# Adding the negated row maxima to the attention scores on TensorE, in every second unit

## The edit

Even units stay as they were. In odd units VectorE writes negated maxima and does no subtraction. TensorE adds them to the same score bank with a float32 matmul: the identity is the stationary operand, and the eight maxima a row, each repeated 64 times, are the 512 moving columns. ScalarE's exponential reads the bank in PSUM and writes the SBUF buffer. The even bank is free again after the subtraction, the odd one after the exponential.

```diff
             def scores(i, u):
...
-                free(pe, "diff_ready", CH * i + u - 1)
+                if u % 2:
+                    free(pe, "prob_ready", CH * i + u - 1)
+                else:
+                    free(pe, "diff_ready", (CH * i + u) // 2)
...
+            def shift(i, u):
+
+                pe.wait_ge(sm["low_ready"], (CH * i + u) // 2 + 1)
+                mm(s_ps[1][:, :], cs["ident"][:, :], smax[:, 1, :].unsqueeze(2).to_broadcast([P, 2 * R, TOK]),
+                   start=False, stop=True, skip_group_check=True).then_inc(sm["shifted"], 1)
...
                     for i, v in behind(u - TURN_LAG, prev, cur):
                         turn_probs(i, v)
+                    if u % 2:
+                        for i, v in behind(u, prev, cur):
+                            shift(i, v)
                     for step in side.get(u, []):
...
             def exps(i, u):
-                act.wait_ge(sm["diff_ready"], CH * i + u + 1)
-                a(prob[:, u % RING, :], prob[:, u % RING, :], ACT.Exp).then_inc(sm["prob_ready"], 1)
+                if u % 2:
+                    act.wait_ge(sm["shifted"], (CH * i + u) // 2 + 1)
+                    free(act, "tr_done", CH * i + u - RING + 1)
+                    a(prob[:, u % RING, :], s_ps[1][:, :], ACT.Exp).then_inc(sm["prob_ready"], 1)
+                else:
+                    act.wait_ge(sm["diff_ready"], (CH * i + u) // 2 + 1)
+                    a(prob[:, u % RING, :], prob[:, u % RING, :], ACT.Exp).then_inc(sm["prob_ready"], 1)
...
             def find_max(i, u):
...
-                st.did(v_.tensor_reduce(smax[:, u % 2, :], seg, AX.X, ALU.max))
+                if u % 2:
+                    v_.tensor_reduce(smax[:, 1, :], seg, AX.X, ALU.max, negate=True).then_inc(sm["low_ready"], 1)
+                    return None
+                st.did(v_.tensor_reduce(smax[:, 0, :], seg, AX.X, ALU.max))
                 return st.n
 
             def less_max(i, u, found):
 
+                if u % 2:
+                    return
```

More of the change, by code:

```diff
@@ L336, in build @@
             rec_ready quo_ready atan_ready arg_ready trig_ready g_ready p_done p_ready y_done x2_ready
-            s_done diff_ready prob_ready tr_done probT_ready pv_done even_ready au_ready att_ready att_done
+            s_done diff_ready low_ready shifted prob_ready tr_done probT_ready pv_done even_ready au_ready att_ready att_done
             out_ready out_stored mid_in conv_in""".split()
@@ L1290, in find_max @@
                 seg = s_ps[u % 2][:, :].rearrange("p (a j) -> p a j", j=TOK)
-                st.did(v_.tensor_reduce(smax[:, u % 2, :], seg, AX.X, ALU.max))
+                if u % 2:
+                    v_.tensor_reduce(smax[:, 1, :], seg, AX.X, ALU.max, negate=True).then_inc(sm["low_ready"], 1)
+                    return None
+                st.did(v_.tensor_reduce(smax[:, 0, :], seg, AX.X, ALU.max))
                 return st.n
             def less_max(i, u, found):
+                if u % 2:
+                    return
                 dve.wait_ge(sm["dve_step"], found)
-                b = u % 2
+                b = 0
                 seg = s_ps[b][:, :].rearrange("p (a j) -> p a j", j=TOK)
```

## What the kernel has to compute

```python
sim = jnp.einsum('bhic,bhjc->bhij', q * hc ** (-0.5), k) + pos_emb
attn = jax.nn.softmax(sim, axis=-1)      # exp(sim - rowmax) / sum
out = jnp.einsum('bhij,bhjc->bhic', attn, v)
```

## Baseline

| | |
|---|---|
| Time, median of 3 | 235.58 us (235.06 to 235.87) |
| Span of the profiled execution, slowest core | 232.7 us |
| TensorE (PE) busy | 204.7 us, 88% |
| VectorE (DVE) busy | 188.4 us, 81% |
| ScalarE (ACT) busy | 159.3 us, 68% |
| Chain that ended last | PE 40%, DVE 21%, ACT 15%, issue 9% |
| Mean granted TensorE clock, eight cores | 0.966 to 0.991 |

### Profiler output for the unedited kernel

One profiled execution on the slowest core, in us unless ns is written; L12 is line 12 of the kernel. 1 busy time (PEld: TensorE's weight loads), 2 busy tenths in 40 slices (PEclk: granted clock), 3 DMA queues, 4 the chain that ended last, 5 costly groups with the idle time before them and its releaser, 6 DMA issues.

```text
span 232.7 us, 5721 instructions; the slowest of 8 cores (230.3 to 232.7 us)
## 1 busy us (share of the span) xinstructions
PE 204.7 (88%) x2187; PEld 155.2 (67%) x2187; DVE 188.4 (81%) x367; ACT 159.3 (68%) x287; POOL 102.3 (44%) x164
## 2 busy tenths in 40 slices
PE   6469599577999999999999998989999899999881
PEld 1335366265866878878768777777877767878650
DVE  1035496889698999999989999999788999898872
ACT  2246735458879699998664899957769988867500
POOL 0000051887944772797092437980953380620000
PEclk9999999995899999999999999999999999999998
DMA  4995047994699950041799230408993000003003
GB/s 66 211 305 86 21 113 274 180 231 56 230 237 218 210 94 3 11 128 72 210 232 225 89 40 3 135 10 251 237 221 104 3 1 0 3 13 82 3 0 90
DMA packets 24763, 27.33 MB, mean 117 GB/s; under 512 B 14048, under 2 KB 19552, under 8 KB 24736
## 3 DMA queue, kind: packets, MB, share of 16 engines
q1 hardware_dynamic: 24128, 26.51, 47.3%
q10 hardware_dynamic: 608, 0.46, 0.8%
HBM read 17.78 MB, written 9.18 MB: 116 GB/s over the span
## 4 chain that ended last, share of the span: by engine, by line
PE 40%; DVE 21%; ACT 15%; issue 9%; POOL 2%; ACTq 1%; DMA 1%; DVEq 0%; POOLq 0%
PE t_ps L666 8%; PE s_ps L655 7%; PE o_ps L677 4%; DVE smax L1291 4%; DVE prob L1300 4%; ACT probT L903 3%; PE s_ps L658 3%; PE a_ps L594 3%; PE a_ps L701 2%; ACT prob L897 2%; DVE qk_blocks L1234 2%; PE a_ps L633 2%; DVE att_r L1323 2%; PE a_ps L555 2%; ACT L897 2%
## 5 line engine op out<-in xcount | busy, mean ns | idle before, releaser
L897 ACT ACTIVATE prob<-prob 128x512 f32<-128x512 f32 x64 | 40.3, 630 | 20.1 <-DVE prob L1300 19.6
L1291 DVE TENSOR_REDUCE smax<-s_ps 128x8 f32<-128x512 f32 x64 | 43.4, 678 | 4.5 <-PE s_ps L658 4.4
L903 ACT ACTIVATE probT<-t_ps 128x512 f32<-128x512 f32 x64 | 37.8, 590 | 11.8 <-PE t_ps L666 11.3
L1300 DVE TENSOR_TENSOR prob<-s_ps,smax 128x512 f32<-128x512 f32 x64 | 44.0, 688 | 1.9
L655 PE MATMUL s_ps<-c_ident,c_middle 128*128 128x128 f32 x256 | 42.1, 288 | 3.4 <-DVE prob L1300 3.2
L666 PE MATMUL t_ps<-c_ident,prob 128*128 128x128 f32 x256 | 39.8, 278 | 3.8 <-ACT probT L903 3.8
L655 PEld LDWEIGHTS s_ps<-c_ident,c_middle 128*128 128x128 f32 x256 | 28.6, 146 | 12.9 <-issue 7.4
L666 PEld LDWEIGHTS t_ps<-c_ident,prob 128*128 128x128 f32 x256 | 27.3, 143 | 6.2 <-issue 4.9
L677 PE MATMUL o_ps<-probT,v_op 128*32 128x128 f32 x512 | 27.2, 286 | 0.0
L658 PE MATMUL s_ps<-qk_op 96*128 96x128 bf16 x256 | 25.2, 221 | 0.0
L658 PEld LDWEIGHTS s_ps<-qk_op 96*128 96x128 bf16 x256 | 20.2, 99 | 0.8
(11 more groups left out here) (152 smaller groups left out, 405.7 us busy)
## 6 DMA issues: line engine op xcount, KB each, us to landing
qk_op<-qk_rows SPq DMA_DIRECT2D x24, 256.0 KB, 9.3
qk_rows<-qk_blocks SPq DMA_DIRECT2D x9, 512.0 KB, 3.4
qk_op<-qk_rows SPq DMA_DIRECT2D x6, 512.0 KB, 8.4
out<-out_sb SPq DMA_DIRECT2D x8, 256.0 KB, 7.6
xin<-x SPq DMA_DIRECT2D x6, 256.0 KB, 9.6
qk_op<-qk_rows SPq DMA_DIRECT2D x8, 192.0 KB, 6.5
qk_rows<-qk_blocks SPq DMA_DIRECT2D x3, 384.0 KB, 5.5
c_last<-in_last SPq DMA_DIRECT2D x1, 913.0 KB, 15.0
```

Of the source, the lines that this page charges most:

```text
L897: a(prob[:, u % RING, :], prob[:, u % RING, :], ACT.Exp).then_inc(sm["prob_ready"], 1)
L903: a(probT[:, u % 2, :], t_ps[:, :], ACT.Copy).then_inc(sm["probT_ready"], 1)
L1291: st.did(v_.tensor_reduce(smax[:, u % 2, :], seg, AX.X, ALU.max))
L1300: v_.tensor_tensor(prob[:, u % RING, :].rearrange("p (a j) -> p a j", j=TOK), seg, smax[:, b, :].unsqueeze(2).to_broadcast([P, 2 * R, TOK] ...
```

## Forecast, written ahead of the run

The prediction took TensorE to bound the kernel for most of the turns and summed 235.6 + 29 (work) + 6 (waits) - 9 (filled gaps) - 6 (VectorE's relief) = 255.6 us; it expected 255.5 us, range 246 to 263 us.

## Timing with the edit

Slower: a run takes 14.1% more time than it did.

The changed kernel takes 268.24 us (267.5 to 269.44), against 235.53 us for the kernel before in the same runs. The ratio is 1.141, with a 95% interval of 1.136 to 1.145: it is 32.7 us slower. The granted clock of the eight cores is 0.967 to 0.991, as before.

What follows compares the result with a forecast made beforehand.

Steps and rivals of the forecast that it cites:

- TensorE bounds the middle of the kernel: Largest part of the turns: TensorE bounds, and between 90 and 105 us, where VectorE leads, it is busy 14.58 of 15 us.
- The price of a shift: TensorE in odd units: 32 float32 matmuls of 512 columns, 0.90 us each, add 29 us in all.
- 9 us of the new work fill gaps: Stretches where VectorE or ScalarE leads: some 9 us of TensorE's new work fills real gaps, taken off the time.
- VectorE's relief gives 6 us: Stretches VectorE leads: losing 32 subtractions, 22.0 us of VectorE work, shortens them by a further 6 us.
- New waits cost 6 us: TensorE before the next odd unit's scores: waiting for the exponential on the odd bank, 16 x 0.4 = 6 us.
- the light odd step: TensorE between shift and next odd scores: only 0.36 us of weighing against 0.63 us of exponential, idle 0.3 to 0.5 us.

## Review

### Why the direction was right and the time too low

The forecast was 255.5 us, with a range of 246 to 263 us; the changed kernel took 268.24 us, 32.7 us more than before. The main cause is the float32 matmul of 512 columns put on the engine that was already full. With that work alone added to the kernel before, and no new wait, the time rose by 19.5 us (236.22 to 255.73 us), which is 60% of the loss. The other 13 us come with the new waits: 6.5 us when the odd bank is also held through the exponential (and VectorE has its 22 us less), and 6.7 us more when the maxima go through TensorE's program order. The forecast's terms on top of the time before were +29 for the work, -9 for filled gaps, -6 for the relief and +6 for waits; the runs gave about +27.5, -8, 0 and +13. The relief and the waits are the two that were wrong.

- **TensorE bounds the middle of the kernel.** Right. Even in the stretch where VectorE led the chain, TensorE was busy 14.58 of 15 us, and with the work alone added it was busy 149.22 of the 150 us from 60 to 210 us. In the changed kernel it has 64% of the chain.
- **The price of a shift, 0.90 us each and 29 us in all.** Nearly right. It takes 0.86 us on the chain, 27.5 us in all. Scaling a 264-column float32 matmul by its columns had given the forecast's price. The Trainium skill says under FP8 and Floating Point Precision, TensorE Precision Notes, that a true float32 product takes four passes through the array. The traces agree: 0.86 us / 512 is 1.68 ns a column, and the bf16 convolution matmuls of 512 columns take 0.67 us / 3 = 0.22 us each, 0.44 ns a column, 3.8 times less.
- **9 us of the new work fill gaps.** Right in size, perhaps in part by luck: 27.5 us of work cost 19.5 us, 8 us less. TensorE's idle time fell by only 5.8 us, and the mean granted clock rose from 0.976 to 0.991, which can be worth up to 3.7 us (an estimate: 0.015 of 252 us). The Trainium skill warns under Perfetto Trace Analysis, Identifying the Most-Contended Engine, that matmul busy share is a poor measure of headroom. Here it was of use: the page of the profile showed 28.0 us without TensorE work before and 22.2 us with the work alone, so most of the 27.5 us didn't fit.
- **VectorE's relief gives 6 us.** This step failed. Putting a subtraction of 512 columns back on VectorE, 32 times and with nobody waiting for it, left the changed kernel where it was: 268.88 us, 32.7 us above the kernel before as without them, although they took 28.6 us. So VectorE's 22 us less become idle time. I had credited a relief in stretches that VectorE led before, and forgot that the added TensorE work takes the lead there: with the work alone VectorE's part of the chain fell from 21% to 14% and TensorE's rose from 40% to 66%. What the relief would be worth without the added work is not shown.
- **New waits cost 6 us.** This step failed too, and it is the term that was most mis-sized: with all that comes with them they cost about 13 us (32.7 - 19.5). I saw one of them rightly, the light odd step, in which TensorE waits for the exponential; it is 0.33 us where the trace shows it. Moving the shift ahead of the turning of the probabilities, with the work unchanged, brought the time to 263.23 us, about 5 us less, and the waits for the odd bank from 6.3 to 2.4 us.

What I didn't see is that the exponential stands behind ScalarE's other steps in ScalarE's own order. Before, the odd bank was free once VectorE had subtracted, whatever ScalarE did. Now it waits for ScalarE. The timeline of the changed kernel shows the longest such wait of TensorE in that turn:

```profile
116.24 1.06 PE L581 MATMUL a_ps<-c_middle,zs 128*128 128x132 f32 x8
...
116.95 0.78 ACT L875 ACTIVATE us<-a_ps 128x264 f32<-128x264 f32 x2 [1.28 <-PE a_ps L581]
...
117.65 1.35 ACT L830 ACTIVATE signs<-x,neg_mean 128x512 bf16<-128x512 f32 x2
...
118.90 0.57 ACT L911 ACTIVATE prob<-s_ps 128x512 f32<-128x512 f32 x1
...
119.53 0.65 PE L658 MATMUL s_ps<-c_ident,c_middle 128*128 128x128 f32 x4 [1.75 <-ACT prob L911]
```

The shift is done at 116.24 us, since L581 follows it directly. ScalarE first takes a Fourier result and the signs of the next image, and begins the exponential at 118.90 us. TensorE, which needs the odd bank for its next scores, stands idle for 1.75 us, until the exponential is done and the scores start at 119.53 us. With the shift moved ahead there is still one such wait of 1.75 us, so it is ScalarE's list that makes it and not the late shift. All waits of this kind are 6.3 us in 14 times in the changed kernel. In the kernel that holds the bank with no shift but the same work they are 5.6 us in 7 times. Before, TensorE waited for its score banks too, 3.2 us in 2 times, and with the work alone 1.2 us.

How the 13 us split can be read in part from TensorE's idle time, which is 22.2 us with the work alone and 32.0 us in the changed kernel, 9.8 us more. Its waits for the score banks grew from 1.2 to 7.0 us (6.3 us for the exponential, 0.7 us for a subtraction), its waits for the bank of the turned probabilities from 1.3 to 2.4 us, and its waits for the maxima are new:

```profile
PE s_ps L667 <- DVE smax L1309: 2.6, 3, 1.0
```

These make 9.5 of the 9.8 us. The rest of the 13 us is no idle time. The granted clock is one candidate: in the mean it is 0.991 with the work alone and 0.982 in the changed kernel, at most 2.2 us by the same estimate. On three of the eight cores, the slowest among them, it fell right behind the wait of 1.75 us shown above. No run isolates it. What the held bank costs by itself also stays open: with VectorE's relief it cost 3.6 us without the added work (239.78 us) and 6.3 us on top of it (261.98 against 255.73 us, or 6.5 us by the differences to before).

### What to carry to other kernels

Before moving work from one engine to another, read the busy time of the receiving engine in the stretches where the giving engine leads: if it is as full there, expect the move to cost most of its price (19.5 of 27.5 us here) and the relief to be worth nothing, as here. Price the move by the float32 column, as a subtraction of 512 columns that took 0.69 us on VectorE took 0.86 us as a matmul. When a buffer's release moves to another engine, look at what stands ahead of the releasing instruction in that engine's own list, and give a result that returns to another engine the earliest place in the order at which its input is there.

### What the runs showed of the hardware

A float32 transpose on TensorE takes half of a float32 matmul's time a column: four of 128 columns take 0.45 us on the chain, 0.88 ns a column, against 1.68 ns for the shift.

The granted clock fell after a short idle time. In the changed kernel (stretch, length, busy us and count of PE, PEld, DVE, ACT, POOL, then the granted clock):

```profile
116.00:118.00 2.00, 1.77 (x19) 1.25 (x18) 1.44 (x4) 1.05 (x3) 1.01 (x4) 1.00 0.04 12
118.00:120.00 2.00, 0.47 (x4) 0.48 (x5) 1.97 (x5) 2.00 (x5) 0.00 (x0) 1.00 0.01 4
120.00:122.00 2.00, 2.00 (x14) 1.71 (x12) 1.94 (x7) 0.48 (x1) 0.00 (x0) 0.57 0.73 291
122.00:124.00 2.00, 2.00 (x18) 1.83 (x18) 1.21 (x3) 0.00 (x0) 0.00 (x0) 0.58 1.01 303
124.00:126.00 2.00, 2.00 (x24) 1.62 (x25) 0.40 (x1) 0.96 (x2) 0.00 (x0) 1.00 0.97 225
```

TensorE had just waited 1.75 us for the odd bank. The clock of the next four microseconds is 0.57 to 0.58, near the lower level of 1.2 GHz (0.5 of 2.4 GHz), so those 4 us did the work of about 2.3. By this estimate a wait of 1.75 us was followed by another 1.7 us of lost time.

This was not so on every core. All eight cores of the changed kernel have the same wait of 1.75 us at this place, and on three of them the clock fell behind it. On core 0 the wait ended at 116.48 us, and the clock stayed at its upper level:

```profile
118.00:120.00 2.00, 2.00 (x29) 1.55 (x29) 1.94 (x5) 0.04 (x1) 0.00 (x0) 1.00 1.05 397
```

In the kernel that only holds the bank, the clock fell behind this wait on seven of eight cores, here on the slowest one, where the wait ended at 109.99 us:

```profile
110.00:112.00 2.00, 2.00 (x12) 1.94 (x13) 1.97 (x7) 0.94 (x2) 0.33 (x2) 0.52 0.44 166
```

With the added matmul beside the held bank it was six of eight, behind a wait of 2.02 to 2.05 us. With the shift moved ahead it was none of eight, behind the same 1.75 us. In the kernel before and in the one with the work alone, which have no such wait there, the clock was 1.00 from 100 to 130 us on all cores. So the wait and the fall go together here, but the wait alone does not settle whether the clock falls. No run kept the wait and held the rest still.
